# One-hot arrays of relation and source block built by ScalarE between two edge passes of a graph network, and target numbers worked out earlier on VectorE

## The chip, the cores and the metric

The kernel runs on one core of a Trainium2 chip, as one launch. The metric is the device time of that core in microseconds (us); the time of a kernel is the median over its runs. Beside the runs there is one profiled execution, with a record of every instruction; its span is the time from the first to the last of them.

## The reference: what is computed

Two graph networks run one after the other on 3125 nodes with 16 features and 103,125 edges (`src`, `dst`, a relation `typ` from 0 to 7, and edge attributes). Cut to what matters here:

```python
# first network: two message layers with weights made for each edge
w = relu(edge_attr @ w1 + b1) @ w2 + b2            # per edge, 320 numbers
msg = einsum(x[dst], w, edge_vec)                  # layer 1: 16 scalars and 4 vectors per edge
out = seg_mean(msg, src, N)                        # summed by source node
s0, v0 = batch_norm(out)                           # rows of 16 + 12 numbers per node
msg = einsum(s0[dst], v0[dst], w', edge_vec)       # layer 2
x = layernorm(x + batch_norm(seg_mean(msg, src, N)))
# second network: two relational layers, a mean for each of 8 relations
for r in range(8):
    mask = edge_type == r
    agg = segment_sum(x[src] * mask, dst) / clip(segment_sum(mask, dst), 1)
    out = out + agg @ W[r]
```

## The kernel before

**Passes.** The edges are padded to 808 tiles of 128; four tiles are a group, and there are 202 groups (`GROUPS`). Four passes go over all groups, one for each layer. In a pass GpSimd gathers the rows of the nodes that a group's edges point to: one indirect DMA for a tile, so four for a group (`gather`, line 419), into a ring of four row buffers; before the gather of group g it waits until the products of group g - 4 are done. TensorE makes the group's edge weights (line 504). VectorE multiplies them with the rows (`products`, line 1178), sums (line 1320 in the second pass), cuts the message into bf16 parts (lines 1136 and 1152) and spreads the parts over a stack (`stack`, line 1162). ScalarE makes 0/1 matrices from distances: `distances` writes the absolute value of (number - column), `masks` writes relu(1 - distance). TensorE then sums the messages by node with matmuls of stack and 0/1 matrix (`scatter`, line 477).

**Between the first and the second pass** there is a chain of small steps (batch norm over the nodes), with `link` after each VectorE instruction: it counts `s_node` up and waits for it. `NODE_VAR1` and `NODE_ROWS1` are counts in that chain. ScalarE takes part with two copies out of PSUM (line 868), one wide copy (line 871), a square root (line 874), a scaling of the edge vectors `sh` (line 876) and a copy `rec` (line 879); then it issues the DMA that stores the node rows in `row_d` (line 882). GpSimd begins the gathers of the second pass when that DMA has landed.

**Arrays for later work.** `as8` (808 tiles x 8 bf16 per partition) holds a one-hot of the source block of each edge; ScalarE reads it in the second pass (line 797). `tsel`, of the same shape, holds the one-hot of the relation; VectorE reads it in the second pass (line 1297). `onehots8` (line 1091) makes one eighth (`PIECES` = 8) of such an array by a comparison on VectorE. The first pieces come in `later_arrays`, after the batch norm; the others in `beside_second_pass`, one after each group of the second pass until group 19. `beside_second_pass` also works out the relation rows of the third pass (`gather_indices`, group 3) and the windows of the target nodes (`target_windows`, groups 4 to 7; its steps are lines 1065, 1066, 1027 to 1030 and 1034 to 1038). `ring_pipelined` writes the first 2 + 4 x `EARLY` groups of VectorE's second pass out one by one; the rest is a loop with four groups in it.

The two places from which the work beside the groups is called:

```python
            for g in range(2 + EARLY * RING):
                step(g, g % 2, g % RING, g // RING + 1)
                beside(g)
```

Of the kernel before, what the change touches and what calls it, by code (L numbers as in the profile page):

```python
# [6 lines left out]
NS, NV, NREL, HID = 16, 4, 8, 32  # L7
# [10 lines left out]
LO4, LO8, LO16 = 784, 392, 196  # L18
# [14 lines left out]
RING = 4  # L33
TURN = 4
PIECES = 8
EARLY = 6
TURNS = (GROUPS - 2) // TURN
TURN3 = 8
TURNS3 = (GROUPS - 2) // TURN3
# [15 lines left out]
Q_ID, Q_ONE, Q_S16 = 0, P, 2 * P  # L55
Q_PAD4, Q_PAD8, Q_KEY4, Q_HI4 = 3 * P, 3 * P + 1, 3 * P + 2, 3 * P + 2 + LO4 // KEYS
Q_KEY8, Q_HI8 = Q_HI4 + 1, Q_HI4 + 1 + C8
Q_END = Q_HI8 + 1


def gnn_kernel(nc, x, dst, src, typ, attr, vec, w1, fcb, w2a, w2b, bn0, bn1, rw1, rr1, rb1, rw2, rr2, rb2, rw1t, rw2t,
               cst16, cst32, out):
    f32, bf16, f16, i32, f32r = mybir.dt.float32, mybir.dt.bfloat16, mybir.dt.float16, mybir.dt.int32, mybir.dt.float32r
    ALU, ACT, AX = mybir.AluOpType, mybir.ActivationFunctionType, mybir.AxisListType.X
# [11 lines left out]
    with ctx:  # L76
# [3 lines left out]
        def sem(name):  # L80
            return ctx.enter_context(nc.semaphore(name))
# [21 lines left out]
        typ_f = sb("typ_f", [P, TILES])  # L103
        s_hi4, s_lo4, s_hi8, s_lo8 = (sb(n, [P, TILES]) for n in ("s_hi4", "s_lo4", "s_hi8", "s_lo8"))
        d_hi4, d_lo4, d_hi8, d_lo8 = (sb(n, [P, TILES]) for n in ("d_hi4", "d_lo4", "d_hi8", "d_lo8"))
        d_lo16, d_seg, bit = sb("d_lo16", [P, TILES]), sb("d_seg", [P, TILES]), sb("bit", [P, TILES])
# [3 lines left out]
        tsel = early[:, :].bitcast(bf16).rearrange("p (t r) -> p t r", r=NREL)  # L110
        sh = sb("sh", [P, TILES, 3])
        norm = sb("norm", [P, TILES])
        we = sb("we", [P, TILES])
# [34 lines left out]
        rec = sb("rec", [P, LO4])  # L148
# [24 lines left out]
        as8 = ysb[:, 8192 - 4 * TILES:8192].bitcast(bf16).rearrange("p (t h) -> p t h", h=8)  # L173
# [6 lines left out]
        PS = ctx.enter_context(nc.psum_tensor("PS", [P, 8, 512], f32))  # L180
        ACC, HP, WP = 0, 2, 4
# [20 lines left out]
        s_pre, s_sqrt, s_rt = sem("edge_arrays_made"), sem("norm_squared"), sem("norm_rooted")  # L202
        s_edge_made, s_node, s_pe, s_act = sem("per_edge_ready"), sem("node_step"), sem("node_product"), sem("node_root")
        s_tab, s_ysb, s_out = sem("table_stored"), sem("table_rows_made"), sem("out_stored")
        s_as = sem("source_block_onehots")
        s_at = sem("target_block_onehots")
        s_cnt, s_wide, s_recd = sem("target_counts_placed"), sem("source_counts_wide"), sem("source_counts_placed")
        s_gidx = sem("row_indices_made")
        s_vec, s_dwin = sem("vectors_loaded"), sem("target_windows_made")
        s_srow, s_srow_t, s_srow_sb, s_srow_d = sem("source_columns_packed"), sem("source_rows_made"), sem("source_rows_copied"), sem("source_rows_stored")  # L210
# [546 lines left out]
        def _(eng):  # L757
            act = nc.scalar.activation
# [102 lines left out]
            def root(n, value):  # L861
                eng.wait_ge(s_node, value)
                act(st[0:n, 3:4], st[0:n, 3:4], ACT.Sqrt).then_inc(s_act, 1)

            r2c = r2[:, :, FT - NREL:FT].rearrange("p (h c) f -> p c h f", h=16)
            eng.wait_ge(s_pe, 2)
            for c in range(C16):
# [2 lines left out]
            eng.wait_ge(s_node, NODE_COUNTS)  # L870
            act(cnt_wide, cnt[:, :].rearrange("p (h c) -> p c h", h=8).unsqueeze(3).broadcast_to([CH, C8, 8, NS]), ACT.Copy)\
                .then_inc(s_wide, 1)
            eng.wait_ge(s_node, NODE_VAR1)
            act(nst[:, 0:NS + NV], nst[:, 0:NS + NV], ACT.Sqrt).then_inc(s_act, 1)

            act(shf, shf, ACT.Copy, scale=3.0 ** -0.5).then_inc(s_rt, 1)

            eng.wait_ge(s_pe, 5)
            act(rec[:, 0:LO8], PS[:, HP, 0:LO8], ACT.Copy).then_inc(s_recd, 1)
            eng.wait_ge(s_cnt, 1)  # L880
            eng.wait_ge(s_node, NODE_ROWS1)
            eng.dma_start(row_d.rearrange("(p q) f -> p q f", q=NQ), r2[:, :, :]).then_inc(s_tab, 16)

            def pass2(g, b):
                behind(1, g, b)
# [114 lines left out]
        def _(eng):  # L1000
# [19 lines left out]
            def step(ins):  # L1020
                chain[0] += 1
                ins.then_inc(s_sqrt, 1)
                eng.wait_ge(s_sqrt, chain[0])

            def windows(n_lo, hi, width):

                step(v.tensor_scalar(hi[:, :], n_lo[:, :], 1.0 / width, 0.5 / width - 0.5, ALU.mult, ALU.add))
                step(v.tensor_scalar(hi[:, :], hi[:, :], WHOLE, None, ALU.add))
                step(v.tensor_scalar(hi[:, :], hi[:, :], -WHOLE, None, ALU.add))
                step(v.scalar_tensor_tensor(n_lo[:, :], hi[:, :], -float(width), n_lo[:, :], ALU.mult, ALU.add))  # L1030

            def split8(hi4, lo4, hi8, lo8, steps=range(3)):
                if 0 in steps:
                    step(v.tensor_scalar(bit[:, :], lo4[:, :], float(LO8), None, ALU.is_ge))
                if 1 in steps:
                    step(v.scalar_tensor_tensor(hi8[:, :], hi4[:, :], 2.0, bit[:, :], ALU.mult, ALU.add))
                if 2 in steps:
                    step(v.scalar_tensor_tensor(lo8[:, :], bit[:, :], -float(LO8), lo4[:, :], ALU.mult, ALU.add))
# [20 lines left out]
                                            norm[:, :].unsqueeze(2).broadcast_to([P, TILES, 3]), ALU.mult, ALU.mult))  # L1059
                eng.wait_ge(s_edge_made, 1)  # L1060

            def target_windows(portion):

                if portion == 0:
                    step(v.tensor_tensor(bit[:, :], d_seg[:, :], typ_f[:, :], ALU.subtract))
                    step(v.scalar_tensor_tensor(d_lo4[:, :], bit[:, :], LO16 / NREL, d_lo16[:, :], ALU.mult, ALU.add))
                elif portion == 1:
                    windows(d_lo4, d_hi4, LO4)
                elif portion == 2:
                    split8(d_hi4, d_lo4, d_hi8, d_lo8)  # L1070
                else:
                    eng.sem_inc(s_dwin, 1)

            def row_indices():

# [12 lines left out]
            def onehots8(to, numbers, piece, done):  # L1088
                n = TILES // PIECES
                at = slice(piece * n, (piece + 1) * n)  # L1090
                v.tensor_tensor(to[:, at, :], k16[:, K_IOTA:K_IOTA + 8].unsqueeze(1).broadcast_to([P, n, 8]),  # L1091
                                numbers[:, at].unsqueeze(2).broadcast_to([P, n, 8]), ALU.is_equal).then_inc(done, 1)

            def later_arrays():

                onehots8(as8, s_hi8, 0, s_as)
                onehots8(tsel, typ_f, 0, s_rest)
                for a, s in enumerate((s_lo4, s_hi4)):
                    for q, place in enumerate(PICKS):
                        to = bit[:, 2 * a * COLS4:2 * (a + 1) * COLS4].rearrange("p (t q u) -> p t q u", q=len(PICKS), u=TILE_G)  # L1100
                        of = s[:, 0:2 * PAIRS * SPAN * TILE_G].rearrange("p (t k) -> p t k", k=SPAN * TILE_G)
                        v.tensor_copy(to[:, :, q, :], of[:, :, place * TILE_G:(place + 1) * TILE_G]).then_inc(s_srow, 1)
                for a, s in enumerate((s_lo8, s_hi8)):
                    at = 4 * COLS4 + a * COLS3
                    v.tensor_copy(bit[:, at:at + COLS3].rearrange("p (t u) -> p t u", u=TILE_G),
                                  s[:, 0:TURNS3 * TURN3 * TILE_G].rearrange("p (t k) -> p t k", k=TURN3 * TILE_G)[:, :, 0:TILE_G])\
                     .then_inc(s_srow, 1)
                eng.wait_ge(s_rest, 1)

            def beside_second_pass(g):  # L1110
                if g == 0:
                    return
                if g < 3:
                    onehots8(*((as8, s_hi8, 1, s_as) if g == 1 else (tsel, typ_f, 1, s_rest)))
                elif g == 3:
                    eng.wait_ge(s_srow_t, 1)
                    gather_indices()
                elif g < 8:
                    target_windows(g - 4)
                elif g < 20:  # L1120
                    piece = 2 + (g - 8) // 2
                    onehots8(*((as8, s_hi8, piece, s_as) if g % 2 == 0 else (tsel, typ_f, piece, s_rest)))
                else:
                    eng.wait_ge(s_rest, PIECES)

            eng.wait_ge(s_small, 80)
            def tile(g, u):
# [460 lines left out]

NODE_COUNTS = 7
NODE_SUM1 = NODE_COUNTS + 4  # L1590
NODE_SQ1 = NODE_SUM1 + 5
NODE_VAR1 = NODE_SQ1 + 3
NODE_ROWS1 = NODE_VAR1 + 5
# [17 lines left out]
def _constants(np):  # L1611

    row = np.concatenate([np.arange(LO4), np.repeat(np.arange(4), F1), np.repeat(np.arange(4), HID),
                          np.repeat(np.arange(8), NS)])
    c16 = np.ascontiguousarray(np.broadcast_to(row.astype(np.float16), (P, K_END)))
    c32 = np.zeros((P, Q_END), np.float32)
    c32[:, Q_ID:Q_ID + P] = np.eye(P)
    wide = np.arange(P)[None, :]
    c32[:, Q_ONE:Q_ONE + P] = 1
    c32[:, Q_S16:Q_S16 + P] = np.arange(P)[:, None] % NS == wide % NS  # L1620
    c32[:, Q_PAD4] = np.arange(P) < CH - PADS
    c32[:, Q_PAD8] = np.arange(P) // NS < 7
    for c in range(LO4 // KEYS):
        c32[:, Q_KEY4 + c] = np.arange(P) + c * KEYS
    c32[:, Q_HI4] = np.arange(P) // HID
    for c in range(C8):
        c32[:, Q_KEY8 + c] = np.arange(P) + c * CH
    c32[:, Q_HI8] = np.arange(P) // NS
    return c16, c32


# [61 lines left out]
```

## Time and profile before

| what | us |
|---|---|
| median of 3 runs | 4136.02 (4133.83 to 4138.2) |
| profiled execution, its own time | 4139.28 |
| its span | 4137.2 |
| busy in it: TensorE, VectorE, ScalarE, GpSimd | 3723.5, 3692.2, 3154.2, 2949.2 |

The profiled execution is 3.3 us above the median, and 2.1 us of its time lie outside the span. The first pass ends at about 1290 us of the span, the second runs from 1311.8 us (its first gather) to about 2360 us, the third and fourth fill the rest. Shares of busy time are means over these stages, so what bounds a stage is read from the stage's own rows.

### The profile page before, as it was taken

How to read it: one execution, taken by the hardware profiler on the slowest of the kernel's cores; microseconds unless marked ns; L12 is line 12 of the kernel's file. 1: busy time of each engine (PE TensorE's matmuls, PEld its weight loads, DVE VectorE, ACT ScalarE, POOL GpSimd, SP SyncE). 2: the span in 40 equal slices, each digit the busy share in tenths (PEclk: the TensorE clock that was granted, in tenths of full speed). 3: DMA queues.
4: the chain of work that ended last, by engine and by line, in shares of the span. 5: the costliest groups of instructions: out<-in, count | busy, mean ns of one | idle time of the engine just before them, and what ended most of it. 6: DMA issues, size and time to landing. Idle time of an engine off the chain costs nothing.

```text
span 4137.2 us, 87821 instructions
## 1 busy us (share of the span) xinstructions
PE 3723.5 (90%) x22594; PEld 2275.4 (55%) x22594; DVE 3692.2 (89%) x10412; ACT 3154.2 (76%) x7709; POOL 2949.2 (71%) x2900
## 2 busy tenths in 40 slices
PE   7999999999997777777767789999999989999997
PEld 5777777777774333333333345555555545555554
DVE  8999999999998999999999877787778778888887
ACT  7999999999996898888888745455455557777776
POOL 6666666666663777777777567777777757777776
PEclk9999999999998889999999899999999999999999
DMA  3222222222221112111111111111111111111111
GB/s 70 46 45 45 46 44 45 46 45 45 45 44 38 37 41 41 39 41 40 41 40 40 33 50 19 19 19 17 19 19 19 16 37 27 25 26 26 25 25 16
DMA packets 219731, 144.96 MB, mean 35 GB/s; under 512 B 71049, under 2 KB 218927, under 8 KB 219537
## 3 DMA queue, kind: packets, MB, share of 16 engines
q0 software_dynamic: 92544, 37.95, 9.8%
q1 hardware_dynamic: 94688, 79.34, 7.0%
q10 hardware_dynamic: 32432, 26.95, 2.2%
q8 instruction: 21, 0.34, 0.0%
q14 instruction: 46, 0.37, 0.0%
HBM read 111.87 MB, written 32.12 MB: 35 GB/s over the span
## 4 chain that ended last, share of the span: by engine, by line
POOL 39%; PE 32%; issue 15%; DVE 10%; DMA 3%; ACT 1%; DVEq 0%; SPq 0%; ACTq 0%; POOLq 0%
POOL rows L419 28%; PE PS L477 20%; POOL rows L461 10%; PE PS L504 6%; DMA rows<-y_d,cidx_i 2%; PE PS L493 2%; PE PS L482 2%; DVE ysb L1445 1%; PE PS L641 1%; DVE prod L1403 1%; DVE prod L1178 1%; DVE ysb L1455 1%; DVE stk L1162 1%; DVE msg L1320 1%; DVE hids L1531 0%
## 5 line engine op out<-in xcount | busy, mean ns | idle before, releaser
L477 PE MATMUL PS<-low,stk 128*116 128x392 bf16 (+1 forms) x7272 | 1421.6, 345 | 271.8 <-DVE stk L1162 271.5
L477 PEld LDWEIGHTS PS<-low,stk 128*116 128x116 bf16 (+1 forms) x7272 | 819.9, 124 | 730.8 <-DVE stk L1162 373.9
L419 POOL DMA_INDIRECT rows<-in_x,ysb x808 | 847.3, 1049 | 407.5 <-DVE prod L1178 219.2
L419 POOL DMA_INDIRECT rows<-row_d,ysb x808 | 794.9, 984 | 299.5 <-issue 245.0
L419 POOL DMA_INDIRECT rows<-y_d,cidx_i x708 | 716.1, 1011 | 261.3 <-issue 209.1
L461 POOL DMA_INDIRECT rows<-y_d,cidx_i x568 | 587.9, 1035 | 200.8 <-issue 171.5
L1178 DVE TENSOR_TENSOR prod<-PS,rows 128x640 f32<-128x640 f32 x808 | 627.5, 819 | 23.5 <-PE PS L504 4.2
L1162 DVE TENSOR_TENSOR stk<-high,part 128x464 bf16<-128x464 bf16 (+1 forms) x1212 | 463.0, 410 | 0.2
L787 ACT ACTIVATE ldist<-k,s_lo 128x392 bf16<-128x392 f16 x808 | 436.1, 610 | 8.7 <-DVE ysb L1091 1.3
L641 PE MATMUL PS<-low,stk 128*128 128x392 bf16 x2448 | 421.4, 330 | 16.7 <-DVE stk L1455 16.5
L641 PE MATMUL PS<-ysb 128*128 128x392 bf16 x2400 | 412.1, 330 | 6.9 <-DVE ysb L1455 6.9
L781 ACT ACTIVATE ddist<-k,d_lo 128x196 bf16<-128x196 f16 x808 | 363.1, 449 | 0.0
L930 ACT ACTIVATE part<-rest 128x128 bf16<-128x128 f32 x202 | 62.6, 310 | 376.2 <-DVE rest L1136 376.2
L641 PEld LDWEIGHTS PS<-low,stk 128*128 128x128 bf16 x2448 | 237.9, 98 | 195.1 <-DVE stk L1455 28.6
L641 PEld LDWEIGHTS PS<-ysb 128*128 128x128 bf16 x2400 | 234.3, 98 | 176.3 <-DVE ysb L1455 11.2
L1148 DVE TENSOR_SCALAR low<-k,s_lo 128x784 bf16<-128x784 f16 x808 | 317.9, 415 | 0.0
L1320 DVE TENSOR_REDUCE msg<-prod 128x32 f32<-128x640 f32 x404 | 311.2, 813 | 0.0
L778 ACT ACTIVATE dist<-k,s_hi 128x116 bf16<-128x116 f16 x808 | 309.8, 383 | 0.0
L1194 DVE TENSOR_REDUCE msg<-prod 128x40 f32<-128x640 f32 x404 | 309.7, 806 | 0.0
L808 ACT ACTIVATE low<-ldist 128x1568 bf16<-128x1568 bf16 x202 | 302.0, 1495 | 0.1
L504 PE MATMUL PS<-w2b_s,hids 49*128 49x320 f32 x1616 | 280.8, 466 | 10.1 <-DVE prod L1178 10.1
L504 PE MATMUL PS<-w2a_s,hids 49*128 49x320 f32 x1616 | 275.4, 459 | 8.2 <-DVE prod L1178 8.2
(234 smaller groups left out, 6715.4 us busy)
## 6 DMA issues: line engine op xcount, KB each, us to landing
hid_d<-hids ACTq DMA_DIRECT2D x404, 64.0 KB
hids<-hid_d SPq DMA_DIRECT2D x202, 128.0 KB
attr<-in_attr SPq DMA_DIRECT2D x202, 112.0 KB
rows<-y_d,cidx_i POOLq DMA_INDIRECT x1276, 2.4
rows<-in_x,ysb POOLq DMA_INDIRECT x808
rows<-row_d,ysb POOLq DMA_INDIRECT x808
hi_r<-srow_d SPq DMA_DIRECT2D x85, 128.0 KB, 3.2
key_r<-srow_d SPq DMA_DIRECT2D x60, 112.0 KB, 2.8
```

What stands on the lines that cost most here:

```text
L419: eng.indirect_dma_start(rows[r][:, u * (width + room) + room:(u + 1) * (width + room)], None, table, bass.IndirectOffsetOnAxis(idx[:, g * ...
L461: eng.indirect_dma_start(rows4[r][:, u * NS:(u + 1) * NS], None, y2_d, bass.IndirectOffsetOnAxis(cidx_i[:, g * TILE_G + u:g * TILE_G + u + ...
L477: last = mm(PS[0:cols, ACC + half, 0:LO8], stk[b][:, part_, u * cols:(u + 1) * cols], low[b][:, u, half * LO8:(half + 1) * LO8], start=Fal ...
L504: last = mm(PS[:, WP + 2 * h + u, 0:NW1], t[at, h * P:(h + 1) * P], w2[at, :], start=True, stop=True)
L641: last = mm(PS[:, ACC + half, 0:LO8], stk3[m][:, part_, u * P:(u + 1) * P], low3[m][:, u, half * LO8:(half + 1) * LO8], start=False, stop= ...
L778: last = act(dist[:, u * cols:(u + 1) * cols], k16[:, kcol:kcol + cols], ACT.Abs, bias=hi[:, tile(g, u)], scale=-1.0)
L781: last = act(ddist[:, u, :], k16[:, K_IOTA:K_IOTA + LO16], ACT.Abs, bias=d_lo16[:, tile(g, u)], scale=-1.0)
L787: last = act(ldist[:, u, :], k16[:, K_IOTA:K_IOTA + LO8], ACT.Abs, bias=LOW[n][0][:, tile(g, u)], scale=-1.0)
L1148: v.tensor_scalar(low[b][:, u, 0:width], k16[:, K_IOTA:K_IOTA + width], lo[:, tile(g, u)], None, ALU.is_equal)
L1162: last = v.tensor_tensor(stk[b][:, m, 0:w * a].rearrange("p (t h f) -> p t h f", h=a, f=f), high[b][:, 0:w * a].rearrange("p (t h f) -> p ...
L1178: v.tensor_tensor(prod[:, h, :].rearrange("p (t j i) -> p t j i", t=2, j=nj), PS[:, WP + 2 * h:WP + 2 * h + 2, 0:NW1].rearrange("p t (j i) ...
L1320: last = v.tensor_reduce(mv[:, 2 * h:2 * h + 2, :], pv, AX, ALU.add)
```

## The change

ScalarE makes all of `tsel` and all of `as8`, in two steps: for each of the eight numbers n it writes |n - number| for all 808 tiles into every eighth place of the array (`far`), and then relu(1 - distance) over the whole array (`near`). `tsel` is made as soon as ScalarE is done with the first pass; `as8` is made in portions around the square root, the DMA of the rows and the copies; the scaling of `sh` and the copy `rec` come behind that DMA and no longer before it. VectorE makes no piece of either array any more. The nine steps of `target_windows` run in `later_arrays` and take the tile `we` for a scratch instead of `bit`. `EARLY` goes from 6 to 1, so 6 groups of VectorE's second pass are written out and not 26; only `gather_indices` is left beside them. Eight columns with the numbers 0 to 7 are added to the constants.

```diff
-EARLY = 6
+EARLY = 1
...
-Q_END = Q_HI8 + 1
+Q_NUM = Q_HI8 + 1
+Q_END = Q_NUM + 8
...
+            def far(to, numbers, which):
+                for n in which:
+                    last = act(to[:, :, n], numbers[:, :], ACT.Abs, bias=k(Q_NUM + n, 1), scale=-1.0)
+                return last
+
+            def near(to, done):
+                flat = to.rearrange("p t n -> p (t n)")
+                act(flat, flat, ACT.Relu, bias=1.0, scale=-1.0).then_inc(done, 1)
+            eng.wait_ge(s_late, 80)
+            far(tsel, typ_f, range(NREL)).then_inc(s_far[0], 1)
+            eng.wait_ge(s_far[0], 1)
+            near(tsel, s_rest)
             r2c = r2[:, :, FT - NREL:FT].rearrange("p (h c) f -> p c h f", h=16)
             eng.wait_ge(s_pe, 2)
...
                 .then_inc(s_wide, 1)
+            eng.wait_ge(s_node, NODE_BLOCKS)
+            far(as8, s_hi8, range(0, 3))
             eng.wait_ge(s_node, NODE_VAR1)
             act(nst[:, 0:NS + NV], nst[:, 0:NS + NV], ACT.Sqrt).then_inc(s_act, 1)
-
-            act(shf, shf, ACT.Copy, scale=3.0 ** -0.5).then_inc(s_rt, 1)
-
-            eng.wait_ge(s_pe, 5)
-            act(rec[:, 0:LO8], PS[:, HP, 0:LO8], ACT.Copy).then_inc(s_recd, 1)
+            far(as8, s_hi8, range(3, 5))
             eng.wait_ge(s_cnt, 1)
             eng.wait_ge(s_node, NODE_ROWS1)
             eng.dma_start(row_d.rearrange("(p q) f -> p q f", q=NQ), r2[:, :, :]).then_inc(s_tab, 16)
+            act(shf, shf, ACT.Copy, scale=3.0 ** -0.5).then_inc(s_rt, 1)
+            far(as8, s_hi8, range(5, 8)).then_inc(s_far[1], 1)
+            eng.wait_ge(s_pe, 5)
+            act(rec[:, 0:LO8], PS[:, HP, 0:LO8], ACT.Copy).then_inc(s_recd, 1)
+            eng.wait_ge(s_far[1], 1)
+            near(as8, s_as)
...
-            def target_windows(portion):
-
-                if portion == 0:
-                    step(v.tensor_tensor(bit[:, :], d_seg[:, :], typ_f[:, :], ALU.subtract))
-                    step(v.scalar_tensor_tensor(d_lo4[:, :], bit[:, :], LO16 / NREL, d_lo16[:, :], ALU.mult, ALU.add))
-                elif portion == 1:
-                    windows(d_lo4, d_hi4, LO4)
-                elif portion == 2:
-                    split8(d_hi4, d_lo4, d_hi8, d_lo8)
-                else:
-                    eng.sem_inc(s_dwin, 1)
+            def target_windows():
+
+                step(v.tensor_tensor(we[:, :], d_seg[:, :], typ_f[:, :], ALU.subtract))
+                step(v.scalar_tensor_tensor(d_lo4[:, :], we[:, :], LO16 / NREL, d_lo16[:, :], ALU.mult, ALU.add))
+                windows(d_lo4, d_hi4, LO4)
+                split8(d_hi4, d_lo4, d_hi8, d_lo8, bit=we)
+                eng.sem_inc(s_dwin, 1)
...
             def later_arrays():
 
-                onehots8(as8, s_hi8, 0, s_as)
-                onehots8(tsel, typ_f, 0, s_rest)
...
+                target_windows()
                 eng.wait_ge(s_rest, 1)
 
             def beside_second_pass(g):
-                if g == 0:
-                    return
-                if g < 3:
-                    onehots8(*((as8, s_hi8, 1, s_as) if g == 1 else (tsel, typ_f, 1, s_rest)))
-                elif g == 3:
+                if g == 3:
                     eng.wait_ge(s_srow_t, 1)
                     gather_indices()
-                elif g < 8:
-                    target_windows(g - 4)
-                elif g < 20:
-                    piece = 2 + (g - 8) // 2
-                    onehots8(*((as8, s_hi8, piece, s_as) if g % 2 == 0 else (tsel, typ_f, piece, s_rest)))
-                else:
-                    eng.wait_ge(s_rest, PIECES)
...
+NODE_BLOCKS = NODE_SUM1 + 1
```

## Rows read from the trace of the kernel before

**Rows 1.** The page's chain that ended last, by line.

```profile
POOL rows L419 28%; PE PS L477 20%; POOL rows L461 10%; PE PS L504 6%; DMA rows<-y_d,cidx_i 2%; PE PS L493 2%; PE PS L482 2%; DVE ysb L1445 1%; PE PS L641 1%; DVE prod L1403 1%; DVE prod L1178 1%; DVE ysb L1455 1%; DVE stk L1162 1%; DVE msg L1320 1%; DVE hids L1531 0%
```

**Rows 2.** GpSimd's waits, second pass: total us, times, longest.

```profile
POOL rows L419 <- issue: 245.0, 804, 0.3
...
POOL rows L419 <- DVE prod L1178: 0.9, 3, 0.3
```

**Rows 3.** GpSimd's gathers grouped: 1311 to 1484.1 us, then 1484.1 to 2353 us.

```profile
L419 POOL DMA_INDIRECT rows<-row_d,ysb x128 | 133.3, 1041 | 92.2 <-DMA row_d<-r 53.5 <-issue 37.8 <-DVE prod L1178 0.9
...
L419 POOL DMA_INDIRECT rows<-row_d,ysb x680 | 661.6, 973 | 207.2 <-issue 207.2
```

**Rows 4.** Timeline of GpSimd, five gathers: start, duration, idle before.

```profile
1311.82 0.94 POOL L419 DMA_INDIRECT rows<-row_d,ysb  x1 [53.51 <-DMA row_d<-r]
...
1363.50 1.75 POOL L419 DMA_INDIRECT rows<-row_d,ysb  x1 [0.30 <-issue]
...
1390.76 1.48 POOL L419 DMA_INDIRECT rows<-row_d,ysb  x1 [0.30 <-issue]
...
1484.14 0.95 POOL L419 DMA_INDIRECT rows<-row_d,ysb  x1 [0.30 <-issue]
...
2347.64 0.94 POOL L419 DMA_INDIRECT rows<-row_d,ysb  x1 [0.30 <-issue]
```

**Rows 5.** Timeline of VectorE in the second pass.

```profile
1390.29 0.99 DVE L1091 TENSOR_TENSOR early<-k,typ_f 128x808 bf16<-128x808 f16 x1
...
1391.33 1.55 DVE L1178 TENSOR_TENSOR prod<-PS,rows 128x640 f32<-128x640 f32 x2
...
1396.85 1.55 DVE L1178 TENSOR_TENSOR prod<-PS,rows 128x640 f32<-128x640 f32 x2
...
1458.57 1.59 DVE L1178 TENSOR_TENSOR prod<-PS,rows 128x640 f32<-128x640 f32 x2
...
1463.18 1.59 DVE L1178 TENSOR_TENSOR prod<-PS,rows 128x640 f32<-128x640 f32 x2
```

**Rows 6.** Instructions of VectorE grouped, 1311 to 2360 us.

```profile
L1066 DVE SCALAR_TENSOR_TENSOR d_lo<-bit,d_lo 128x808 f32<-128x808 f32 x1 | 1.0, 1000 | 0.0
...
L1027 DVE TENSOR_SCALAR d_hi<-d_lo 128x808 f32<-128x808 f32 x1 | 0.6, 577 | 0.0
```

**Rows 7.** Timeline of ScalarE between the passes.

```profile
1294.37 0.45 ACT L868 ACTIVATE r<-PS 98x128 f32<-98x128 f32 x2 [10.99 <-PE PS L544]
...
1304.61 0.22 ACT L874 ACTIVATE nst<-nst 98x20 f32<-98x20 f32 x1 [9.28 <-DVE nst L1256]
...
1307.56 0.61 ACTq L882 DMA_DIRECT2D row_d<-r  x1
1308.63 2.16 ACT L787 ACTIVATE ldist<-k,s_lo 128x392 bf16<-128x392 f16 x4 [1.30 <-DVE ysb L1091]
1321.67 0.26 ACT L815 ACTIVATE part<-msg 128x64 bf16<-128x64 f32 x1 [10.88 <-DVE msg L1320]
```

**Rows 8.** Instructions of ScalarE grouped by form, whole span.

```profile
L787 ACT ACTIVATE ldist<-k,s_lo 128x392 bf16<-128x392 f16 x808 | 436.1, 610 | 8.7 <-DVE ysb L1091 1.3
L781 ACT ACTIVATE ddist<-k,d_lo 128x196 bf16<-128x196 f16 x808 | 363.1, 449 | 0.0
...
L808 ACT ACTIVATE low<-ldist 128x1568 bf16<-128x1568 bf16 x202 | 302.0, 1495 | 0.1
```

**Rows 9.** Timeline of VectorE between the passes.

```profile
1300.13 1.68 DVE L1249 TENSOR_TENSOR prod<-r 98x896 f32<-98x896 f32 x1
1301.84 1.09 DVE L1250 TENSOR_REDUCE nst<-prod 98x28 f32<-98x896 f32 x1
...
1306.78 0.69 DVE L1263 TENSOR_TENSOR r<-r,bn_s 98x512 f32<-98x512 f32 x1
...
1310.16 0.25 DVE L1105 COPY bit<-s_hi 128x100 f32<-128x100 f32 x1
...
1318.14 0.21 DVE L1295 TENSOR_TENSOR uvec<-rows,sh 128x48 f32<-128x48 f32 x1 [7.74 <-DMA rows<-row_d,ysb]
```

More of the change, by code:

```diff
@@ L207, in gnn_kernel @@
         s_cnt, s_wide, s_recd = sem("target_counts_placed"), sem("source_counts_wide"), sem("source_counts_placed")
+        s_far = [sem("relation_distances"), sem("source_block_distances")]
         s_gidx = sem("row_indices_made")
@@ L1030, in windows, with split8 @@
                 step(v.scalar_tensor_tensor(n_lo[:, :], hi[:, :], -float(width), n_lo[:, :], ALU.mult, ALU.add))
-            def split8(hi4, lo4, hi8, lo8, steps=range(3)):
+            def split8(hi4, lo4, hi8, lo8, steps=range(3), bit=bit):
                 if 0 in steps:
@@ L1628, in _constants @@
     c32[:, Q_HI8] = np.arange(P) // NS
+    c32[:, Q_NUM:Q_NUM + 8] = np.arange(8)
     return c16, c32
```

## Prediction, made before the change was run

> **What bounds the kernel now.** I read the chain of the page first: the largest part, 28%, is GpSimd's gather line [rows 1]; the pass that the change touches most, the second, is to be read from GpSimd. Next its waits there: 804 of its 808 gathers start after a plain 0.3 us of issue, and the products of VectorE, which free the ring, hold it for 0.9 us in all [rows 2]. So GpSimd runs back to back from its first to its last gather, and the pass is as long as its 808 gathers. VectorE's work counts there only if it makes a gather longer, and it does. The grouped gathers show it: the first 128 (32 groups) take 1041 ns each, the other 680 take 973 [rows 3]. By their starts, 32 groups last 1484.14 - 1311.82 = 172.3 us, 5.385 a group; the next 169 last 2347.64 - 1484.14 = 863.5 us, 5.109 a group [rows 4].
>
> What is in the long gathers? One that starts at 1390.76 takes 1.48 us where 0.94 is the rule [rows 4]. A one-hot piece of VectorE had begun at 1390.29 and lasted 0.99; the products that follow started at 1391.33 [rows 5]. From 1391.33 to the next group's products at 1396.85 are 5.52 us, and later, with no extra work, 4.61 [rows 5]. The extra piece is the 0.9 us between them. With it VectorE needs more than GpSimd's 5.109, falls behind, and hurries afterwards; it is busy without a gap in both states, and gathers run into its instructions. With 4.61 us of work in a group of 5.109 it must later wait for rows, and that is the state of the 680.
>
> **The change, part by part.** *One-hot pieces and target numbers leave the second pass.* VectorE then has 4.61 us of work for a group of 5.109 and waits for rows from the start. If the first 32 groups run as the later 169 do, they save 32 x (5.385 - 5.109) = **8.8 us**. The bound above is a gather that never gets longer: 0.94 us [rows 4] and 207.2 / 680 = 0.305 of issue [rows 3], 4.98 a group, 13.0 us. The bound below is nothing, if the long gathers have another cause.
>
> *The target numbers in the wait for the first rows.* After the batch norm VectorE makes two pieces and eight copies until 1310.41, then idles 7.74 us until the first rows at 1318.14 [rows 9]. The pieces go (2 x 0.9), the nine steps come: five at 1.00 and four at 0.58 [rows 6], 7.3 us, and some 0.3 us for the waits between them. They end near 1310.4 - 1.8 + 7.6 = 1316.2, before the rows. If that cover were gone, the surplus would delay the first products, and GpSimd's ring has four groups of room for it. But GpSimd starts its gathers at 1311.82 [rows 4], so three or four of them run beside these steps, and the same steps stood beside the gather of 1363.50 that took 1.75 us, 0.8 too long [rows 4]. I take **0.5 us** of loss, between nothing and two such gathers, 1.6 us, nearer to nothing because the steps then had products right behind them and now have an idle VectorE. On this the Trainium skill speaks against the change (page "SBUF — State Buffer", section "Who interferes with whom"): a VectorE instruction with two SBUF inputs, or a fast 32-bit one, and GpSimd exclude each other for a whole instruction. By it all 4.4 us from 1311.8 to 1316.2 would be lost and the sum would be near 4132; the gather of 1363.50 shows 0.8.
>
> *`gather_indices` stays at group 3*: two steps of 0.58 and one of 1.00 [rows 6], 2.2 us in which VectorE falls behind; at 5.109 - 4.61 = 0.5 a group it needs four or five groups to come back. If these cost as much as the first 32 do, that is 5 x 0.28 = 1.4 us; if nothing, 0. I take **0.7 us**.
>
> *ScalarE's new work.* It has waited 10.99 us when its copy starts at 1294.37, so it is free at 1283.4 [rows 7]. Cost of one `far`: an ACTIVATE of 392 elements takes 610 ns and one of 196 takes 449, so 0.82 ns an element; 808 take 610 + 416 x 0.82 = 952 ns [rows 8]. Four of 610 ns take 2.16 us together [rows 7], 93 ns less for each that follows, so a further `far` costs F = 0.86 us. Eight are 7.0 us. One `near`, 6464 elements: 1495 ns + 4896 x 0.82 = 5.5 us [rows 8]. `tsel` is ready near 1283.4 + 12.8 = 1296.2, with 0.3 for two waits; VectorE needs it at 1318. The copies of line 868 come 1.8 us later than now; only the DMA of the rows needs the first, and the wide copy's reader, TensorE, stands in order behind a later batch-norm sum, so this costs nothing. ScalarE is free near 1297.3. Three `far` of `as8` wait for a block number that is ready before 1300.1 (the squares follow it [rows 9]) and take 2.7, to 1302.8; the square root is wanted at 1304.6 [rows 7]: 1.8 us to spare. Two more end at 1304.83 + 1.8 = 1306.7, and the DMA waits for VectorE until 1306.78 + 0.69 = 1307.47 [rows 9]: 0.8 to spare. Nothing before the DMA moves.
>
> Behind it stand the scaling of `sh` (2424 elements, 2.2), three `far` (2.7), `rec` (0.5), `near` (5.5) and the distances of group 0 (2.2): 13.1 us from 1307.6, or 1308.2 if the issue of 0.61 holds ScalarE [rows 7]. They end at 1320.7 to 1321.3; the first message calls for ScalarE at 1321.67 [rows 7]. Queued behind them are VectorE's first rest and stack, but GpSimd reads only the products and could bear some ten microseconds there. So: **0 us**, with little room.
>
> What no row shows is ScalarE writing two bytes in every sixteen. The nearest is VectorE: 896 elements written with gaps take 1.68 us, the same 896 read without gaps 1.09 [rows 9], 1.54 times. By that a `far` has 0.66 x 1.54 + 0.29 = 1.31 us and F is 1.22: `tsel` and the copies end near 1300.2, three `far` at 1303.9, two more at 1307.4: still in time, by a hair. So both bounds cost nothing, and I take nothing; but beyond F = 1.22 each 0.1 us more in F delays the DMA by 13 x 0.1 = 1.3 us. The Trainium skill warns here too ("Advanced Engine Details and Errata", section "SBUF Cachelines"): accesses that each fall in another 16 bytes pay a penalty. It gives no size; no trace here shows it for ScalarE.
>
> *The unrolling* from 26 to 6 groups: VectorE's loop begins at group 26 now, and the products at 1458.57 (group 25) and 1463.18 (group 26) stand across that place 4.61 apart [rows 5], so a turn of the loop is not seen; 0. The larger constants ride in a load of the first pass; 0.
>
> **Sum.** 8.8 - 0.5 - 0.7 = 7.6 us less: 4139.3 - 7.6 = 4131.7 for the profiled execution, which lies 3.3 above the median of the runs; against that median **4128.4 us**, 0.18% less. What a measurement can tell from no change is 0.2%, 8.3 us, so below 4127.7 counts as faster. Its own range is 4124 to 4132.
>
> **The rivals.** *Gathers without any hold-up.* With VectorE waiting from the start, the gathers never meet its two-input instructions, as at 1311.82 [rows 4]: 13.0 - 1.2 = 11.8 less, 4124.2. Against it: the later 680, in the same state, average 973 ns and not 940 [rows 3].
>
> *No relief.* The long gathers belong to the start of the pass, or come from instructions of VectorE that stay: 4136, nothing gained. For it: 973 ns is itself above 0.94 us [rows 3, 4], so some hold-ups come from work that stays; against: the long gather of 1390.76 lies over a one-hot piece and ends within the products behind it, at 1392.24 [rows 4, 5].
>
> *The target numbers shut GpSimd out* for the whole 4.4 us: 8.8 - 4.4 - 0.7 = 3.7 less, 4132.3. Against: beside the same steps the gather of 1363.50 lost 0.8 us and not its whole time [rows 4]. This is the rule of the Trainium skill's page "SBUF — State Buffer", cited above.
>
> *ScalarE's gapped writes are slow*, the one that ends on the other side. Place: the `far` calls ahead of the square root and the DMA of the rows. From F = 1.22 on the DMA slides by 13 us for each us of F; at F = 1.8 the 7.6 us are gone, at 2.45 the kernel is 0.2% slower, at 2.5 it takes 4128.4 + 13 x 1.28 = 4145. For it: no row shows such a write. Against: VectorE's price is 1.54 times, and this needs three times for each element.
>
> **How the numbers follow.** The forecast 0.64, no hold-up 0.13, no relief 0.09, target numbers 0.07, slow writes 0.07. The first case straddles the 0.2% line, somewhat more on the side of no change (0.45 of it counts as faster); with the second this gives 0.43 faster. No relief, the target numbers and the rest of the first give 0.52 the same; slow writes far enough 0.05 slower. The range reaches from the second case to just beyond no change: 4122 to 4138.
>
> **What the profile after would show.** Right: the first 128 gathers near 973 ns each and 32 groups in some 164 us; VectorE idle before each group from about group 9 on; ScalarE's `far` near 0.95 us, the square root and the DMA of the rows as far apart as now; VectorE still idle before the first rows. Wrong: gathers of 1.04 us without the pieces (no relief), long gathers only before the first rows (target numbers), ScalarE ending its `far` after VectorE asks for the root (slow writes). A second pass shorter by eight while the total does not move would mean that the third pass gave it back, which no row suggests.

## The result, and the profile after

The changed kernel takes 4157.93 us (median of 6 runs, 4156.69 to 4159.69), the kernel before 4135.35 us beside it: ratio 1.0053, interval 1.0043 to 1.0064. It is slower by 22.6 us; the forecast was 4128.4, and the range ended at 4138. The profiled execution after took 4156.89 us, 17.6 more than the profiled one before. The two differences are 5.0 us apart, because the profiled execution before lies 3.9 us above its median and the one after 1.0 below; no row accounts for these 5 us.

Where the time went is seen on ScalarE. This is its timeline in the changed kernel from the end of the first pass on (start, duration, engine and line, output and input, idle time before); the square root is L890 now, the DMA of the rows L894, the first distances of the second pass L789, the first message L817; `early` is the tile that holds `tsel`, `ysb` the one that holds `as8`:

```profile
1282.44 29.09 ACT L869 ACTIVATE early<-typ_f,k 128x808 bf16<-128x808 f32 x8
1311.57 5.59 ACT L874 ACTIVATE early<-early 128x6464 bf16<-128x6464 bf16 x1
1317.07 0.43 ACT L882 ACTIVATE r<-PS 98x128 f32<-98x128 f32 x2
...
1317.90 11.03 ACT L869 ACTIVATE ysb<-s_hi,k 128x808 bf16<-128x808 f32 x3
1328.41 0.54 ACT L890 ACTIVATE nst<-nst 98x20 f32<-98x20 f32 x1
1328.50 4.05 ACT L869 ACTIVATE ysb<-s_hi,k 128x808 bf16<-128x808 f32 x1
1331.67 0.61 ACTq L894 DMA_DIRECT2D row_d<-r  x1
...
1355.04 2.16 ACT L789 ACTIVATE ldist<-k,s_lo 128x392 bf16<-128x392 f16 x4
1357.10 0.24 ACT L817 ACTIVATE part<-msg 128x64 bf16<-128x64 f32 x1
```

Eight `far` calls take 29.09 us and not 7.0. Grouped by form, one takes 4.07 us by itself, where 0.95 was counted; they overlap, so a further one adds some 3.6.

```profile
L869 ACT ACTIVATE early<-typ_f,k 128x808 bf16<-128x808 f32 x8 | 29.1, 4068 | 0.0
```

`near` came as counted, 5.59 us for 5.5. So `tsel` is done at 1317.2 instead of 1296, and the root runs at 1328.4, where it ran at 1304.6 before [rows 7]. VectorE's timeline shows who pays, first for the root, then for group 0's message, because ScalarE reaches that at 1357.1 only. The line between them is VectorE's last step before the DMA of the rows:

```profile
1329.05 0.28 DVE L1261 RECIPROCAL nst<-nst 98x20 f32<-98x20 f32 x1 [25.25 <-ACT nst L890]
...
1330.90 0.69 DVE L1265 TENSOR_TENSOR r<-r,bn_s 98x512 f32<-98x512 f32 x1
...
1357.37 0.22 DVE L1138 TENSOR_TENSOR rest<-msg,part 128x64 f32<-128x64 f32 x1 [9.02 <-ACT part L817]
```

GpSimd's timeline, to be laid beside [rows 4]: the first three gathers, the two beside `gather_indices`, the first of group 32 and that of the last group.

```profile
1335.56 1.12 POOL L421 DMA_INDIRECT rows<-row_d,ysb  x1 [78.11 <-DMA row_d<-r]
1336.99 1.35 POOL L421 DMA_INDIRECT rows<-row_d,ysb  x1 [0.30 <-issue]
1338.65 1.34 POOL L421 DMA_INDIRECT rows<-row_d,ysb  x1 [0.30 <-issue]
...
1371.73 1.82 POOL L421 DMA_INDIRECT rows<-row_d,ysb  x1 [0.30 <-issue]
1373.86 1.34 POOL L421 DMA_INDIRECT rows<-row_d,ysb  x1 [0.30 <-issue]
...
1503.42 0.94 POOL L421 DMA_INDIRECT rows<-row_d,ysb  x1 [0.31 <-issue]
...
2364.26 0.94 POOL L421 DMA_INDIRECT rows<-row_d,ysb  x1 [0.30 <-issue]
```

And its gathers grouped, the first 128 and the other 680, as in [rows 3]:

```profile
L421 POOL DMA_INDIRECT rows<-row_d,ysb x128 | 128.8, 1007 | 116.8 <-DMA row_d<-r 78.1 <-issue 38.1 <-DVE prod L1180 0.6
...
L421 POOL DMA_INDIRECT rows<-row_d,ysb x680 | 658.7, 969 | 207.2 <-issue 205.7 <-DVE prod L1180 1.5
```

The gathers start 1335.56 - 1311.82 = 23.7 us later than before. From the first gather to that of the last group are 1028.7 us after and 1035.8 before, 7.1 less. Together that is 16.6 later at the last group, of the 17.6 by which the two profiled executions differ. So the relief is there, with a total near the forecast 7.6, and a delay of 24 us ahead of it is new. Only 4.5 of the 7.1 us lie in the first 32 groups (167.9 against 172.3), where the forecast had all of it. The other 2.7 lie in the later groups, where it had none; they recur in e5 below but not in e7, and no run tells why.

### The profile page after: what moved, and what is told of

It reads as the page before. It is cut to its first block, busy times and chain, and to the rows that moved or that the text cites. A ratio compares the mean times of both kernels' runs of the same rounds, so it can differ in the third digit from the quotient of the medians.

```text
span 4155.1 us, 87945 instructions
## 1 busy us (share of the span) xinstructions
PE 3729.6 (90%) x22594; PEld 2278.5 (55%) x22594; DVE 3676.5 (88%) x10396; ACT 3220.7 (78%) x7727; POOL 2941.4 (71%) x2900
## 4 chain that ended last, share of the span: by engine, by line
POOL 39%; PE 32%; issue 15%; DVE 8%; ACT 3%; DMA 3%; DVEq 0%; SPq 0%; ACTq 0%; POOLq 0%
POOL rows L421 29%; PE PS L479 20%; POOL rows L463 10%; PE PS L506 6%; PE PS L495 2%; PE PS L484 2%; DMA rows<-y_d,cidx_i 2%; PE PS L643 1%; DVE ysb L1447 1%; DVE prod L1405 1%; ACT early L869 1%; ACT ysb L869 1%; DVE ysb L1457 1%; DVE prod L1180 1%; PE PS L696 0%
## 5 line engine op out<-in xcount | busy, mean ns | idle before, releaser
L1164 DVE TENSOR_TENSOR stk<-high,part 128x464 bf16<-128x464 bf16 (+1 forms) x1212 | 461.3, 407 | 0.2
L789 ACT ACTIVATE ldist<-k,s_lo 128x392 bf16<-128x392 f16 x808 | 436.0, 610 | 9.0
```

What stands on the lines that cost most here:

```text
L789: last = act(ldist[:, u, :], k16[:, K_IOTA:K_IOTA + LO8], ACT.Abs, bias=LOW[n][0][:, tile(g, u)], scale=-1.0)
L1164: last = v.tensor_tensor(stk[b][:, m, 0:w * a].rearrange("p (t h f) -> p t h f", h=a, f=f), high[b][:, 0:w * a].rearrange("p (t h f) -> p ...
```

## The experiments

Theory A: a `far` is slow because it writes two bytes in every sixteen. Theory B: it is slow for its 32-bit input, for the constant that it reads through a pointer (`k(...)`), or for what runs beside it. The second question was what the relief of the gathers is worth, and whether it comes from the one-hots or from the target numbers. Each kernel was timed beside the kernel before; ratios are to that, with their intervals. e4_gaps is not in the table: it ran once, for the durations of single instructions.

| run | ratio to before | interval |
|---|---|---|
| changed kernel | 1.0053 | 1.0043 to 1.0064 |
| e1_planar | 1.0008 | 0.9998 to 1.0017 |
| e2_planar_targets_beside | 1.0006 | 0.9996 to 1.0015 |
| e3_targets_only | 1.0011 | 1.0002 to 1.0020 |
| e5_dense | 0.9986 | 0.9977 to 0.9995 |
| e6_dense_targets_beside | 0.9986 | 0.9977 to 0.9995 |
| e7_scratch | 0.9985 | 0.9976 to 0.9994 |
| e8_spread | 0.9996 | 0.9987 to 1.0005 |
| e9_root_first | 1.0060 | 1.0046 to 1.0073 |

**e1_planar**: each number's 808 values side by side.

```diff
-        tsel = early[:, :].bitcast(bf16).rearrange("p (t r) -> p t r", r=NREL)
+        tsel = early[:, :].bitcast(bf16).rearrange("p (r t) -> p r t", r=NREL)
...
-                    last = act(to[:, :, n], numbers[:, :], ACT.Abs, bias=k(Q_NUM + n, 1), scale=-1.0)
+                    last = act(to[:, n, :], numbers[:, :], ACT.Abs, bias=k(Q_NUM + n, 1), scale=-1.0)
...
-                v.tensor_tensor(tval[:, :, :], tsel[:, tiles(g), :], rv[:, :, RT - NREL:RT], ALU.mult).then_inc(s_t, 1)
+                v.tensor_tensor(tval[:, :, :], tsel[:, :, tiles(g)].rearrange("p r t -> p t r"), rv[:, :, RT - NREL:RT], ALU.mult).then_inc(s_t, 1)
```

> The changed kernel with both arrays laid out number by number (8 runs of 808 in a row) instead of tile by tile, so that each far writes 808 neighbours; the readers read with a step of 808. Theory A (the writes of two bytes in every sixteen are what is slow): a far falls from 3.6 us to 0.95 (0.86 for a further one), the square root is done at 1304 to 1305 us and no longer at 1329, the DMA of the rows goes at about 1307, and with the relief of the gathers that the prediction counted the kernel takes 7 to 9 us less than before, ratio to before 0.998. Theory B (the place does not matter: a far is slow because of its 32-bit input, its pointer or what runs beside it): far stays near 3.6 us and the ratio near 1.005. If reading with a step of 808 is as dear as writing was, ScalarE's line that widens as8 grows from 0.61 us to over 0.7 and the second pass is no shorter than before: ratio 1.000.

The part of theory A that speaks of ScalarE came out. Its timeline:

```profile
1282.24 6.97 ACT L869 ACTIVATE early<-typ_f,k 128x808 bf16<-128x808 f32 x8
...
1303.60 0.22 ACT L890 ACTIVATE nst<-nst 98x20 f32<-98x20 f32 x1 [2.83 <-DVE nst L1258]
...
1306.55 0.61 ACTq L894 DMA_DIRECT2D row_d<-r  x1
```

Eight `far` in 6.97 us, the counted 7.0, and ScalarE waits for the root's input again. With the gaps gone, the whole delay is gone. But the kernel is no faster than before, ratio 1.0008 and not 0.998. Its gathers, grouped as above:

```profile
L421 POOL DMA_INDIRECT rows<-row_d,ysb x128 | 128.6, 1005 | 91.9 <-DMA row_d<-r 53.2 <-issue 38.1 <-DVE prod L1180 0.6
...
L421 POOL DMA_INDIRECT rows<-row_d,ysb x680 | 667.5, 982 | 207.2 <-issue 207.2
```

The first 128 are shorter than before (1041 ns), but the later 680 are longer (982, against 973 before and 969 in the changed kernel), and that gives the gain back. The expectation had a ratio of 1.000 too, but for another cause: ScalarE's line that widens `as8` was to grow from 0.61 to over 0.7 us. It takes 0.62 us here and in e5, which reads `as8` without the step. The cause is found with e7.

**e2_planar_targets_beside**: e1 with `EARLY` 2 and

```diff
-                target_windows()
...
+                elif 4 <= g < 8:
+                    target_windows(g - 4)
```

> As the planar kernel, but the nine target-number steps stand beside groups 4 to 7 of the second pass again, as before the change. If VectorE's extra work lengthens gathers until VectorE has caught up, 7.4 us of extra work cost some 10 groups more behind at 0.28 us: 2 to 4 us slower than the planar kernel, ratio to before 0.9988. If the target numbers cost as much ahead of the first rows as beside the groups: the same as planar.

1.0006, the same as e1: the second branch. As far as these intervals tell, the target numbers cost as much ahead of the first rows as beside the groups.

**e3_targets_only**: the kernel before, with the target numbers alone moved ahead (`target_windows()` in `later_arrays`, none beside groups 4 to 7).

> The kernel before with one part of the change alone: the nine target-number steps ahead of the first rows, all one-hot pieces still on VectorE. By the same count it gains 2 to 4 us, ratio 0.9993; ScalarE does not change. If the target numbers shut GpSimd's first gathers out, it gains nothing or loses up to 1 us.

A miss: the one part alone makes the kernel slower, 1.0011, and the first 128 gathers longer, 1097 ns against 1041 before. A gather with a piece beside it shows why. GpSimd's gathers grouped and its timeline come first, then VectorE's timeline around that gather:

```profile
L419 POOL DMA_INDIRECT rows<-row_d,ysb x128 | 140.4, 1097 | 92.2 <-DMA row_d<-r 53.5 <-issue 38.4 <-DVE prod L1175 0.3
```

```profile
1386.95 2.16 POOL L419 DMA_INDIRECT rows<-row_d,ysb  x1 [0.30 <-issue]
```

```profile
1387.17 0.99 DVE L1087 TENSOR_TENSOR early<-k,typ_f 128x808 bf16<-128x808 f16 x1
1388.08 0.21 DVE L1133 TENSOR_TENSOR rest<-msg,part 128x64 f32<-128x64 f32 x1
1388.22 1.54 DVE L1175 TENSOR_TENSOR prod<-PS,rows 128x640 f32<-128x640 f32 x2
...
1391.92 0.23 DVE L1292 TENSOR_TENSOR uvec<-rows,sh 128x48 f32<-128x48 f32 x1 [0.57 <-DMA rows<-row_d,ysb]
```

The piece starts 0.22 us after the gather, and the gather lasts until 1389.11, within the products that follow: 1.2 us lost, where the pieces of the kernel before cost 0.5 [rows 4]. Not being behind any more, VectorE then waits for the rows of that very group. The piece holds up a gather that VectorE is about to need.

**e4_gaps**: the disputed cost by itself, in the kernel before.

```diff
+            for gap_ in (1, 2, 4, 8):
+                tried(gap[:, 0:TILES * gap_].rearrange("p (t n) -> p t n", n=gap_)[:, :, 0], typ_f[:, :])
+            for gap_ in (1, 2, 4):
+                tried(wide_of[:, 0:TILES * gap_].rearrange("p (t n) -> p t n", n=gap_)[:, :, 0], typ_f[:, :])
+            for run in (2, 4):
+                tried(gap[:, 0:TILES // run * 8].rearrange("p (t n) -> p t n", n=8)[:, :, 0:run],
+                      typ_f[:, :].rearrange("p (t n) -> p t n", n=run))
+            tried(gap[:, 0:144], k16[:, 0:144])
+            tried(gap[:, 0:144], k16[:, 0:1152].rearrange("p (t n) -> p t n", n=8)[:, :, 0])
```

> The kernel before with eleven ScalarE instructions added between the passes, each waited for, each writing 808 (two of them 144) results of an absolute difference, and two of VectorE; what they write is overwritten later, so the output is the same. Written with steps of 2, 4, 8 and 16 bytes in bf16, 4, 8 and 16 bytes in 32 bits, in runs of 2 and of 4 bf16 in every 16 bytes, and 144 read with a step of 2 and of 16 bytes. Theory A: 0.95 us without gaps, about 4 us for one bf16 in every 16 bytes, between them for shorter steps; runs of 4 in 16 bytes cheap if what counts is the number of 16-byte places per result. Theory B: all 808 alike, about 4 us. VectorE with the gap: 1.5 times without, as between the passes, if the two engines share the price; about 0.6 and 0.6 if not.

The view of the line's instructions in short windows, two neighbours a row (durations in ns: shortest, median, longest; first and last start). In the order of the loops above the eleven are 952, 1208, 2122, 3917, then 971, 1020, 1734, then 1018, 967, then 416, 556:

```profile
L869 ACT ACTIVATE early<-typ_f,k x2: 952/1080/1208, 1283.0 to 1284.0; 128x808 bf16<-128x808 f32 x2
L869 ACT ACTIVATE early<-typ_f,k x2: 2122/3020/3917, 1285.2 to 1287.4; 128x808 bf16<-128x808 f32 x2
L869 ACT ACTIVATE early<-typ_f,k x2: 971/996/1020, 1291.3 to 1292.3; 128x808 f32<-128x808 f32 x2
L869 ACT ACTIVATE early<-typ_f,k x2: 1018/1376/1734, 1293.4 to 1295.1; 128x808 f32<-128x808 f32 x1, 128x808 bf16<-128x808 f32 x1
L869 ACT ACTIVATE early<-typ_f,k x2: 967/992/1018, 1295.1 to 1296.2; 128x808 bf16<-128x808 f32 x2
L869 ACT ACTIVATE early<-k x2: 416/486/556, 1297.2 to 1297.6; 128x144 bf16<-128x144 f16 x2
```

VectorE's two, 808 bf16 without gaps and with one in every sixteen bytes:

```profile
L1309 DVE TENSOR_SCALAR early<-typ_f x2: 580/1272/1964, 1307.2 to 1307.8; 128x808 bf16<-128x808 f32 x2
```

Theory A stands, theory B falls: same input, same pointer, same place, and only the step of the output moves the time from 0.95 to 3.92 us. It is not the gap alone: two neighbouring bf16 in every sixteen bytes (1.02 us for 808) cost almost nothing, one alone four times. VectorE pays for such writes too, 3.4 times, more than either branch of the expectation.

**e5_dense**: the change, its `far` writing 808 neighbours. The arrays then do not hold the one-hots, so this kernel leaves a part of the computation out; the readers and all else are as in the change.

```diff
-                    last = act(to[:, :, n], numbers[:, :], ACT.Abs, bias=k(Q_NUM + n, 1), scale=-1.0)
+                    last = act(flat[:, n * TILES:(n + 1) * TILES], numbers[:, :], ACT.Abs, bias=k(Q_NUM + n, 1), scale=-1.0)
```

> The changed kernel with each far writing its 808 results side by side instead of into every eighth place; readers and layout stay, so the one-hot arrays hold the wrong numbers (that part of the computation is changed). It is the change without its gapped writes and without the planar readers. If the gapped writes are the whole loss and the rest of the prediction's sum holds: 6 to 9 us less than before, ratio 0.998, the first 128 gathers near 975 ns. If the relief is small and the planar readers cost nothing: the same as the planar kernel, 1.0008, gathers near 985 ns. A read of tsel with a step of 808 makes the instruction at the top of each group longer (planar: steady groups 5.15 us against 5.11), so the difference to planar should lie in the groups from 32 on, some 6 us.

GpSimd's gathers, grouped as above:

```profile
L421 POOL DMA_INDIRECT rows<-row_d,ysb x128 | 128.3, 1002 | 91.9 <-DMA row_d<-r 53.2 <-issue 38.1 <-DVE prod L1181 0.6
...
L421 POOL DMA_INDIRECT rows<-row_d,ysb x680 | 659.7, 970 | 207.2 <-issue 207.2
```

Ratio 0.9986: the change without its gaps is faster than the kernel before, by 0.05 to 0.23%. The first 128 gathers take 1002 ns, not the hoped-for 975. Against e1 the later 680 are 667.5 - 659.7 = 7.8 us shorter; some 6 were expected of the readers.

**e6_dense_targets_beside**: e5 with the edit of e2.

> As e5_dense, with the target numbers beside groups 4 to 7 as before the change (the one-hot arrays hold the wrong numbers here too). If the target numbers ahead of the first rows cost what four gathers of 1.34 us lost in the planar kernel (1.5 us), and beside the groups about the same: equal to e5_dense within 2 us.

The first 128 gathers, grouped:

```profile
L421 POOL DMA_INDIRECT rows<-row_d,ysb x128 | 129.1, 1008 | 91.9 <-DMA row_d<-r 53.2 <-issue 37.8 <-DVE prod L1186 0.9
```

0.9986 again, equal to e5. So the gain comes with the one-hots. What moving the target numbers brings is too small for these ratios; in the profiled executions it is 129.1 - 128.3 = 0.8 us in the first 128 gathers.

**e7_scratch**: a full computation without gaps and with `tsel` tile by tile, as its reader on VectorE likes it.

```diff
-            far(tsel, typ_f, range(NREL)).then_inc(s_far[0], 1)
+            far(as8, typ_f, range(NREL)).then_inc(s_far[0], 1)
             eng.wait_ge(s_far[0], 1)
-            near(tsel, s_rest)
+            near(tsel, as8.rearrange("p r t -> p t r"), s_rest)
...
-            far(as8, s_hi8, range(3, 5))
+            eng.wait_ge(s_rest, 1)
+            far(as8, s_hi8, range(0, 3))
```

> A version with the full computation: far writes tsel's distances side by side into the place of as8, near reads them with a step of 808 and writes tsel tile by tile without gaps; as8 stays number by number (only ScalarE reads it), and all of its far calls come behind the square root and the DMA. near of tsel reads one in 16 bytes or more: by the 144 that took 556 ns against 416 it should take 5.6 + 6464 x 0.97 ns = 12 us, so ScalarE is free for the two copies at 1301 and for the root at 1304: not late. as8 is then done near 1321 and the distances of group 0 near 1324, 2.5 us late but without GpSimd waiting. Ratio as e5_dense, 0.998, if the reading is no dearer than that; 1.002 if it costs four times.

ScalarE's timeline, then GpSimd's later gathers, grouped:

```profile
1289.56 11.31 ACT L873 ACTIVATE early<-ysb 128x6464 bf16<-128x6464 bf16 x1
...
1303.95 0.22 ACT L887 ACTIVATE nst<-nst 98x20 f32<-98x20 f32 x1 [2.23 <-DVE nst L1256]
```

```profile
L421 POOL DMA_INDIRECT rows<-row_d,ysb x680 | 661.9, 973 | 207.2 <-issue 206.9 <-DVE prod L1178 0.3
```

The reading `near` takes 11.31 us (12 expected) and still ends before the root is wanted. Ratio 0.9985 (0.9976 to 0.9994): this version beats both kernels. With `as8` number by number and `tsel` tile by tile the later gathers are back at 973 ns, so e1 lost its gain to the layout of `tsel`, which VectorE reads with a step of 808 there.

**e8_spread**: e7 with `EARLY` 6 and one target-number step beside each even group from 8 to 24.

> e7_scratch with the nine target-number steps one by one beside the even groups 8 to 24 of the second pass (26 groups written out again). Each step of 0.6 or 1.0 us is near the 0.5 us that VectorE has to spare in a group, so it should be back in step within two groups: the first 128 gathers as short as the later ones, 1 to 2 us less than e7_scratch, ratio 0.9975. If any extra work beside a gather costs a fixed 0.3 to 0.5 us, nine steps cost 3 to 4 us and it is no faster than e7_scratch.

GpSimd's first 128 gathers grouped, then a gather of its timeline, then VectorE's step beside that gather:

```profile
L421 POOL DMA_INDIRECT rows<-row_d,ysb x128 | 134.1, 1047 | 91.9 <-DMA row_d<-r 53.2 <-issue 38.1 <-DVE prod L1194 0.6
```

```profile
1366.18 2.08 POOL L421 DMA_INDIRECT rows<-row_d,ysb  x1 [0.30 <-issue]
```

```profile
1366.46 0.99 DVE L1080 TENSOR_TENSOR bit<-d_seg,typ_f 128x808 f32<-128x808 f32 x1
```

The second branch, and dearer than it said: 0.9996, and the first 128 gathers at 1047 ns are as long as before with all the pieces. A little work beside many groups costs more than the same work beside four (e6, 1008 ns). e8 also has 26 groups written out and not 6, but the time lies at the steps: the nine gathers beside them, the first of them shown with its step, take 1.50 to 2.13 us.

**e9_root_first**: the changed kernel, all eight gapped `far` of `as8` behind the root and the DMA.

> The changed kernel with its gapped writes, but all eight far calls of as8 behind the square root, the DMA of the rows and the scaling of sh. If the place of the writes ahead of the root and the DMA is what costs: tsel ends at 1317 us, the root comes at 1318 and no longer at 1328, the DMA at 1321, and the kernel is 10 us shorter than the changed one, ratio to before 1.003. If ScalarE's total of 69 us is what counts wherever it stands: as8 is ready near 1360 instead of 1355, group 0's first message waits until 1361, the products of group 1 end at 1364, and GpSimd, four groups ahead, waits some 13 us for them; then nothing is gained, ratio 1.005 to 1.006.

The root did come 10.7 us earlier, at 1317.7, and the ratio is 1.0060. ScalarE's timeline at the root, VectorE's at group 0's message, and GpSimd's at the first gather of group 5:

```profile
1317.73 0.22 ACT L888 ACTIVATE nst<-nst 98x20 f32<-98x20 f32 x1
```

```profile
1360.66 0.22 DVE L1135 TENSOR_TENSOR rest<-msg,part 128x64 f32<-128x64 f32 x1 [23.32 <-ACT part L817]
```

```profile
1362.62 0.94 POOL L421 DMA_INDIRECT rows<-row_d,ysb  x1 [12.43 <-DVE prod L1177]
```

It waits 12.4 us for the products of group 1 (13 expected), which wait for ScalarE. Moving the slow writes behind the DMA does not help; there are too many.

## Why the prediction was wrong, point by point

**The step that failed** is the cost of `far` in ScalarE's new work: "So both bounds cost nothing, and I take nothing". F, the cost of a further `far`, was put between 0.86 and 1.22 us; by the timeline it is 29.09 / 8 = 3.6. What was taken at nothing became a delay of the first gather by 23.7 us. The upper bound came from VectorE writing four-byte results with gaps, at 1.54 times; it set a multiplication beside a sum, two different instructions. That row was near in kind and far in the thing that mattered: e4 shows ScalarE at 1.79 times for four bytes in sixteen (1734 against 971), but at 4.1 times for two.

**The rival that came true** is the fourth, the gapped writes, with a chance of 0.07. Its mechanism was right, its place only in part, its rate too high. With F = 3.6, 4128.4 + 13 x (3.6 - 1.22) gives 4159, and 4157.9 was measured; that this fits to a microsecond is partly luck. The DMA went 24.1 us later, not 31: only the eleven `far` ahead of the root delay it. Behind the root it waits for VectorE, whose last step ends at 1330.90 + 0.69 = 1331.59, and it is issued at 1331.67, while the twelfth `far` still runs. The 7 us that the formula has too many are mostly made up by the 5 us in the medians that no row accounts for. Group 0 waits 9 us for ScalarE afterwards. That GpSimd "could bear some ten microseconds there" was right: in the changed kernel no gather of the pass after the first starts more than 0.31 us after the one before it has ended, while 23 us of such waiting in e9 held it for 12.4.

**The warning against the change** deserved more weight. The Trainium skill ("Advanced Engine Details and Errata", "SBUF Cachelines") warns of accesses that each fall in another 16 bytes, and e4 agrees, 3917 against 952 ns. The Trainium skill's note on cachelines in "SBUF — State Buffer" (section "Door 1: The DMA port swizzle") calls a step of up to 8 bf16 or 4 fp32 free; measured, 8 bf16 cost 4.1 times and 4 fp32 1.8 times, so here the measurement decides.

**What bounds the second pass** was read rightly: GpSimd runs back to back, its gathers make the pass, and VectorE counts only through their length. That it lengthens them by falling behind is not borne out; pieces beside them do it. In the changed kernel it starts 9 us behind, and the first 128 gathers take 1007 ns; in e5, where it waits for rows early, they take 1002; in e3, where it waits as well but has pieces beside it, 1097. **The relief** was right in kind and too large: 8.8 - 1.2 = 7.6 was counted, e5 shows 0.14% (0.05 to 0.23%), some 6 us, with 7.6 inside the interval. The short side is the first 128 gathers, 1002 ns and not 973: 133.3 - 128.3 = 5.0 us and not 8.8. **`gather_indices`**, taken at 0.7, is a part of that: in the changed kernel the two gathers beside it take 1.82 and 1.34 us, 1.3 too long together. **The target numbers**: 0.5 us was too little, but the range of 0 to 1.6 held; in the changed kernel the first three gathers take 1.12, 1.35 and 1.34 us, 1.0 too long together. The rule by which all of 4.4 us would be lost did not come true. What they gain in the second pass is small, 0.8 us by e6. **No relief** and **gathers without any hold-up** are both excluded by e5: 1002 ns lies between 1041 and 940, and neither 1 nor the 0.9972 of the second lies in its interval. **The unrolling** at nothing: e5 and e6, with 6 and 10 groups written out, agree; its cost by itself was not tried.

The later gathers that are too long all meet an instruction that stays, `stack` (L1164). One such gather in the changed kernel, and VectorE's timeline at its start:

```profile
1469.62 1.23 POOL L421 DMA_INDIRECT rows<-row_d,ysb  x1 [0.30 <-issue]
```

```profile
1469.28 0.75 DVE L1164 TENSOR_TENSOR stk<-high,part 128x512 bf16<-128x512 bf16 x2
1469.94 0.22 DVE L1138 TENSOR_TENSOR rest<-msg,part 128x64 f32<-128x64 f32 x1
```

Of the later 680, all 87 that take over 1.00 us start while `stack` runs; of the 593 others, 81 do. That VectorE's instructions with two inputs in SBUF hold a gather up fits these rows, but it does not say why the 81 were spared, and no run isolated one kind of instruction; that stays open.

## What to carry to other kernels

Before handing an engine a write with gaps, price it from a row of that engine with that element size; if none exists, treat the price as open and lay the array out so that the writer writes neighbours and one reader pays. When GpSimd issues gathers back to back, an idle slot of VectorE is not free: count what each moved instruction does to the gathers beside it, and keep such work in one block. A rival whose own formula fits, but which seems unlikely only because a similar row was cheap, belongs inside the range.

## What the runs showed of the hardware that was not expected

- ScalarE, 808 results: bf16 with a step of 4, 8 and 16 bytes 1.21, 2.12 and 3.92 us against 0.95 dense; 32-bit with 8 and 16 bytes 1.02 and 1.73 against 0.97; pairs of bf16 in every 16 bytes 1.02. From these, a stretch of 16 bytes costs about the same, 3.9 to 4.8 us per 808 of them, however many lone two-byte writes are in it (4 x 1.21, 2 x 2.12, 3.92), and about half of that or less by four-byte ones (1.73, 2 x 1.02). With the prediction's estimate of 0.29 us for each instruction taken off, it is 3.6 to 3.7 and 1.4 to 1.5 us.
- VectorE pays for the same lone two-byte writes 1964 against 580 ns.
- A read with a step of 1616 bytes cost ScalarE twice a dense one (11.31 against 5.59 us for 6464). With such a layout read by VectorE in a short instruction of each group, GpSimd's later gathers take 982 ns (e1) and not 970 (e5).
